# Third sums merged with the first stage's output, the gate as weight side, and work moved beside a sort

## The edit

`first_gnn_out` and the third `static_sums` become one stage, `last_sums`. Counts now lie by destination tile: the first four tiles in the memory of `xr`, the other 21 in the room behind it. As tiles of counts have been used, x is loaded over the first four and the skipped part over the next five; GpSimd adds the bias to the latter, VectorE adds both, and TensorE turns and multiplies finished tiles in groups of up to three between the aggregations from tile 16 on. The clearing of `results` moves to the second pass. In both routings the gate matrix is loaded as weights and four tiles (500 columns) stream through it; the 8 x 500 result is copied by ScalarE and turned back by tile. In the sort the pieces of work begin at round 3 of 18 and end before the last round, and `both` is stored in five parts.

```diff
 # sort_edges
-                move(sp, g.both, both, both_out)
+                    move(sp, g.both[:, :, m * CHUNK:(m + 1) * CHUNK, :], both[:, :, m * CHUNK:(m + 1) * CHUNK, :], both_out)
...
-                slots, pieces = (J - 1) * T // STRETCH, 2 * len(TWOS) + T
+                FROM, TILL = 3, J - 1
+                slots, pieces = (TILL - FROM) * T // STRETCH, 2 * len(TWOS) + T
...
-                        while j > 0 and d % STRETCH == 0 and begun * slots < pieces * ((j - 1) * (T // STRETCH) + d // STRETCH + 1):
+                        slot = (j - FROM) * (T // STRETCH) + d // STRETCH
+                        while d % STRETCH == 0 and begun < pieces and begun * slots < pieces * (slot + 1):
 # build_blocks
-                    nc.scalar.copy(g.counts[:, bass.ds(s, 1), lo:lo + k * P].rearrange("p a (u e) -> p (a u) e", e=P),
+                    counts, at = (g.counts, BASES[j] - FIRST) if j else (g.first_counts, 0)
+                    nc.scalar.copy(counts[:, at:at + k, bass.ds(s, 1), :].rearrange("p u a e -> p u (a e)"),
 # last_sums, in place of first_gnn_out
+    RING, FROM = 4, 16
+    begun = lambda k: 0 if k < FROM else min(3 * (k - FROM + 1), k - 1)
+    tiles = lambda k: range(begun(k - 1), begun(k))
...
+                sp.wait_ge(aggregated, FIRST)
+                for c in range(NM):
+                    move(sp, xr[:, part(c), :], g.x.rearrange("(t p) d -> p t d", p=P)[:, part(c), :], x_in[c])
+                sp.wait_ge(aggregated, FIRST + 5)
+                for c in range(NM):
+                    move(sp, skip[:, part(c), :], g.skip[:, part(c), :], skip_in[c])
...
+                    pool.wait_ge(skip_in[c], 32)
+                    nc.gpsimd.tensor_tensor(skip[:, part(c), :], skip[:, part(c), :],
+                                            ba[:, None, :].to_broadcast([P, FEW, D]), ALU.add).then_inc(skipped, 1)
...
+                def turn_and_multiply(first, last):
+                    for q in range(first, last):
+                        turn(q)
+                        if q > first:
+                            multiply(q - 1)
+                    multiply(last - 1)
+                for k in range(T):
+                    if k >= 2:
+                        pe.wait_ge(agg_read, k - 1)
+                    for s in range(T):
+                        mm = nc.tensor.matmul(p_agg[k % 2][0:P, 0:3 * C0], counts_of(g, k)[:, s, :],
+                                              now[:, s, :, :].rearrange("p k c -> p (k c)"),
+                                              start=(s == 0), stop=(s == T - 1))
+                    mm.then_inc(aggregated, 1)
...
+                    if begun(k) > begun(k - 1):
+                        turn_and_multiply(begun(k - 1), begun(k))
+                turn_and_multiply(begun(T - 1), T)
...
+                for k in range(T):
+                    update(k, k % 2)
+                    for q in tiles(k):
+                        while bases * FEW <= q:
+                            base(bases)
+                            bases += 1
+                        add(q)
 # route_first (route_second alike)
+                def turn_back(q):
+                    pe.wait_ge(gate_read, q + 1)
+                    t0, k = QUADS[q]
+                    for t in range(t0, t0 + k):
+                        mm = nc.tensor.transpose(p_gate[0:P, t * NE:(t + 1) * NE], by_gate[:, t * P:(t + 1) * P],
+                                                 g.ident[0:NE, 0:NE])
+                    mm.then_inc(gated, 1)
...
-                    for t in range(t0, t0 + k):
-                        for f in range(F):
-                            mm = nc.tensor.matmul(p_gate[0:P, t * NE:(t + 1) * NE], xT[:, f, t * P:(t + 1) * P],
-                                                  gate[:, f, :], start=(f == 0), stop=(f == F - 1))
-                    mm.then_inc(gated, 1)
+                    for f in range(F):
+                        mm = nc.tensor.matmul(p_by_gate[0:NE, 0:k * P], gate[:, f, :], xT[:, f, t0 * P:(t0 + k) * P],
+                                              start=(f == 0), stop=(f == F - 1))
+                    mm.then_inc(gate_done, 1)
+                    if q >= 1:
+                        turn_back(q - 1)
```

More of the change, by code:

```diff
@@ L649 @@
 NG = len(GROUPS)
+FIRST = GROUPS[0]
 EPS = 1e-5
@@ L1049, in clear_rows, with counts_of @@
     pool.wait_ge(done, -(-n // 10) * 16)
+def counts_of(g, d):
+    return g.first_counts[:, d] if d < FIRST else g.counts[:, d - FIRST]
 def static_sums(nc, g, i):
-    go_on = i < 2
     now, after = g.parts[i % 2], g.parts[(i + 1) % 2]
@@ L1071, in over_tiles @@
         def over_tiles(body):
-            for d in range(T + 3 if go_on else T):
+            for d in range(T + 3):
                 body(d, d % 2)
@@ L1118, in body @@
                         aggregate(d, b)
-                    if go_on and within(d - 2):
+                    if within(d - 2):
                         multiply(d - 2, b)
-                    if go_on and within(d - 1):
+                    if within(d - 1):
                         turn(d - 1, 1 - b)
@@ L1162, in update @@
                     dve.wait_ge(before_relu, d + 1)
-                    if go_on and again(d):
+                    if again(d):
                         dve.wait_ge(h_turned, d - 1)
[L1165 to L1169, removed]
+                    V.tensor_scalar_max(h_now[:, b, :], summed[:, b, 1, :], 0.0).then_inc(h_ready, 1)
                 def split(n, b):
@@ L1187, in body @@
                         update(d, b)
-                    if go_on and within(d - 3):
+                    if within(d - 3):
                         split(d - 3, 1 - b)
@@ L1192, in _, with last_sums @@
                 dve.wait_ge(h_ready, T)
-def first_gnn_out(nc, g):
+def last_sums(nc, g):
+    RING, FROM = 4, 16
+    now = g.parts[0]
+    xr, skip = g.xr, g.room[:, 0:2 * T * D].bitcast(F32).rearrange("p (t c) -> p t c", t=T)
     with stage(nc) as (ctx, sem):
         sb = lambda n, s, d: ctx.enter_context(nc.sbuf_tensor(unique(n), s, d))
[L1200 to L1208, removed]
+        ps = lambda n, k: [ctx.enter_context(nc.psum_tensor(unique(f"{n}{b}"), [128, 512], F32)) for b in range(k)]
+        summed, hT = sb("summed_l", [P, 2, 2, C0], F32), sb("hT_l", [C0, 2, P], F32)
+        wa, ba = sb("wa_l", [C0, D], F32), sb("ba_l", [P, D], F32)
+        p_agg, p_turn, p_out = ps("p_agg_l", 2), ps("p_turn_l", 2), ps("p_out_l", RING)
+        aggregated, agg_read, before_relu, h_ready = sem("aggregated_l"), sem("agg_read_l"), sem("before_relu_l"), sem("h_ready_l")
+        turned, turn_read, out_done, out_read = sem("turned_l"), sem("turn_read_l"), sem("out_done_l"), sem("out_read_l")
+        FEW = 5
+        NM = T // FEW
+        x_in, skip_in = [sem(f"x_in_l{m}") for m in range(NM)], [sem(f"skip_in_l{m}") for m in range(NM)]
+        wa_in, ba_in, skipped, based = sem("wa_in_l"), sem("ba_in_l"), sem("skipped_l"), sem("based_l")
+        row = lambda a, t: a[:, t, :]
+        part = lambda c: slice(FEW * c, FEW * (c + 1))
+        begun = lambda k: 0 if k < FROM else min(3 * (k - FROM + 1), k - 1)
+        tiles = lambda k: range(begun(k - 1), begun(k))
         with nc.Block() as block:
@@ L1213, in _ @@
                 sp.dma_start(wa[:], g.L0_gnn_W_aggr[0:C0, :]).then_inc(wa_in, 16)
-                for m in range(T // CHUNK):
-                    move(sp, skip[:, at(m), :], g.skip[:, at(m), :], skip_in[m])
+                sp.dma_start(ba[:], g.L0_gnn_b_aggr[None, :].to_broadcast([P, D])).then_inc(ba_in, 16)
+                sp.wait_ge(aggregated, FIRST)
+                for c in range(NM):
+                    move(sp, xr[:, part(c), :], g.x.rearrange("(t p) d -> p t d", p=P)[:, part(c), :], x_in[c])
@@ new lines, in _ @@
+                sp.wait_ge(aggregated, FIRST + 5)
+                for c in range(NM):
+                    move(sp, skip[:, part(c), :], g.skip[:, part(c), :], skip_in[c])
+            @block.gpsimd
+            def _(pool):
+                pool.wait_ge(ba_in, 16)
+                for c in range(NM):
+                    pool.wait_ge(skip_in[c], 32)
+                    nc.gpsimd.tensor_tensor(skip[:, part(c), :], skip[:, part(c), :],
+                                            ba[:, None, :].to_broadcast([P, FEW, D]), ALU.add).then_inc(skipped, 1)
@@ L1217, in _, with turn @@
             @block.tensor
             def _(pe):
[L1219 to L1228, removed]
+                def turn(q):
+                    pe.wait_ge(h_ready, q + 1)
+                    if q >= 2:
+                        pe.wait_ge(turn_read, q - 1)
+                    nc.tensor.transpose(p_turn[q % 2][0:C0, 0:P], row(g.h, q), g.ident[0:P, 0:P]).then_inc(turned, 1)
@@ new lines, in multiply @@
+                def multiply(q):
+                    pe.wait_ge(turn_read, q + 1)
+                    if q >= RING:
+                        pe.wait_ge(out_read, q - RING + 1)
```

(60 more changed lines are left out.)

66 lines of the change are left out of this document (46 added, 20 removed).

## What the kernel has to compute

```
# first graph network, on layernorm(x); 64 features are convolved, the rest is skipped over
for i in range(3):
    x_static = relu(gcn_conv(x_static, src, dst, W_static[i], b_static[i]))
ew = gelu(x @ W1 + b1) @ W2 + b2
x_dyn_agg = segment_sum(x_conv[dst] * ew[src], src)
out = concat([x_static + x_dyn_agg, x_skip]) @ W_aggr + b_aggr     # x + out goes on
# routing of both expert layers, on layernorm(x)
logits = xn @ gate_w + gate_b      # 8 experts, the best one or the best two
```

## Baseline

| what | value |
|---|---|
| median time | 2112.64 us |
| profiled execution: time, span | 2112.6 us, 2110.9 us |
| TensorE, VectorE, ScalarE, GpSimd busy | 82%, 45%, 24%, 17% |
| sort's rounds, 63 to 145 us: TensorE and VectorE busy, clock | 72.00 us, 80.49 us, 1.00 |
| just ahead of them, 43 to 63 us: TensorE busy, clock | 8.50 us, 0.51 |
| end of the sort, 145 to 162 us: DMA share | 0.41 |
| output of the first stage, 682 to 730 us: TensorE busy, DMA share | 18.28 us, 0.59 |
| first routing, 752 to 783 us: TensorE busy, clock | 29.56 us, 0.50 |
| second routing, 1729 to 1765 us: TensorE busy, clock | 31.21 us, 0.50 |

### Its profile

One profiled execution on the slowest core, in us unless ns is written; L12 is line 12 of the kernel. 1 busy time (PEld: TensorE's weight loads), 2 busy tenths in 40 slices (PEclk: granted clock), 3 DMA queues, 4 the chain that ended last, 5 costly groups with the idle time before them and its releaser, 6 DMA issues. The chain is left out here.

```text
span 2110.9 us, 31267 instructions
## 1 busy us (share of the span) xinstructions
PE 1723.6 (82%) x10491; PEld 1224.4 (58%) x10491; DVE 949.7 (45%) x2140; ACT 506.1 (24%) x1181; POOL 358.3 (17%) x444
## 2 busy tenths in 40 slices
PE   3779999949889366999849999999999615799990
PEld 2668999948879263666524445555444315466660
DVE  8888999966664453445550001110100455233334
ACT  3437888851110011221120000000000101222220
POOL 0103333311000003332100000000000000455550
PEclk7999999979999657999969999999999855999995
DMA  4023444430001541333096534445655070122226
GB/s 80 25 67 117 136 139 139 137 110 2 2 2 62 125 161 50 112 97 100 10 225 162 152 102 108 112 112 139 174 149 152 0 220 25 45 57 58 59 50 183
DMA packets 117678, 208.83 MB, mean 99 GB/s; under 512 B 31659, under 2 KB 93534, under 8 KB 117063
## 3 DMA queue, kind: packets, MB, share of 16 engines
q1 hardware_dynamic: 83860, 174.59, 29.9%
q0 software_dynamic: 25056, 23.92, 4.3%
q10 hardware_dynamic: 8650, 8.87, 1.7%
HBM read 141.46 MB, written 68.19 MB: 99 GB/s over the span
## 5 line engine op out<-in xcount | busy, mean ns | idle before, releaser
L2040 PE MATMUL bank_w<-strips_w,room_w 125*128 125x500 f32 (+1 forms) x700 | 268.9, 546 | 19.2 <-POOL strips_w L1925 17.2
L2040 PE MATMUL bank_w<-strips_w,later_w 125*128 125x500 f32 (+1 forms) x700 | 264.1, 539 | 3.2 <-DVE aggT_w L2103 1.6
L2040 PEld LDWEIGHTS bank_w<-strips_w,room_w 125*128 125x128 f32 x700 | 128.4, 193 | 161.9 <-issue 161.5
L2040 PEld LDWEIGHTS bank_w<-strips_w,later_w 125*128 125x128 f32 x700 | 126.3, 191 | 141.4 <-issue 139.5
L815 DVE TENSOR_TENSOR hot_b<-hot_b,marks 125x1512 bf16<-125x1512 bf16 (+1 forms) x175 | 151.0, 863 | 23.1 <-DVE hot_b L808 0.8
L908 PE MATMUL p_cw<-hot_b 125*125 125x252 bf16 x625 | 152.0, 279 | 6.0 <-ACT counts L859 1.9
L911 PE MATMUL p_cw<-hot_b 125*125 125x126 bf16 x1250 | 151.0, 221 | 0.0
L911 PEld LDWEIGHTS p_cw<-hot_b 125*125 125x125 bf16 x1250 | 145.6, 139 | 0.0
L1098 PE MATMUL p_agg<-xparts,counts 125*125 125x192 bf16 x1250 | 111.0, 251 | 35.3 <-PEq L63 35.3
L844 POOL COPY degs_now<-marks 125x16 bf16 (+3 forms) x175 | 90.0, 515 | 275.2 <-PE p_cw L911 192.8
L1098 PEld LDWEIGHTS p_agg<-xparts,counts 125*125 125x125 bf16 x1250 | 109.3, 141 | 35.6 <-issue 35.6
(11 more groups left out here) (416 smaller groups left out, 2679.0 us busy)
## 6 DMA issues: line engine op xcount, KB each, us to landing
strips_w<-weights_dram SPq DMA_DIRECT2D x50, 875.0 KB
strips_w<-weights_dram SPq DMA_DIRECT2D x50, 492.2 KB
weights_dram<-h SPq DMA_DIRECT2D x100, 218.8 KB
w_first<-in_L_ffn_w_dram SPq DMA_DIRECT2D x16, 1024.0 KB
weights_dram<-h SPq DMA_DIRECT2D x75, 164.1 KB
w_all<-in_L_ffn_W_dram SPq DMA_DIRECT2D x16, 512.0 KB
y_u<-results_dram SPq DMA_DIRECT2D x10, 560.0 KB
strips_w<-weights_dram SPq DMA_DIRECT2D x50, 101.6 KB
```

Source lines behind the costliest of these rows:

```text
L2040: mm = nc.tensor.matmul(bank[2 * c + f][:, 0:k * P], rows[:, s, f * 128:(f + 1) * 128], strips[:, n % RING, lo:lo + k * P], start=(s == 0) ...
```

## A guess before measuring

Three stretches, each set by something else: the output stage mostly by loads of x and skip, the sort by TensorE after the change. Savings of 27, 10 and 4 us sum to 41 off 2112.6, giving 2071 us, range 2048 to 2088.

## Measured

Run time went down by 1.7%.

| | before | after |
|---|---|---|
| median (four runs each, side by side) | 2111.19 us | 2075.62 us |
| lowest to highest | 2106.35 to 2116.4 | 2070.71 to 2077.22 |
| ratio, 95% interval | | 0.9827 [0.9802, 0.9852] |
| span of the profiled execution | 2110.9 us | 2074.0 us |
| mean granted clock | 0.898 | 0.918 |

The account below looks back on a forecast made before the run.

Parts of the forecast that it names:

- the merged pass and output stage: Third pass's sums with the output stage: ends near 709 us instead of 735.8, 27 us saved, the main term.
- the two routings: Gate products of both routings: fewer, wider products and perhaps a higher clock, taken as 5 us each, 10 in all.
- the sort: Sort stage: storing both earlier uses 5.49 us idle at its end, 4 us saved; VectorE's vanished 7.95 us stall counted as nothing.
- the early loads: Merged stage: loads of x and skip, 6.4 MB, start after 4 and 9 of 25 tiles, near 640 and 650 us.
- 0.49 us per tile for a turn and product: Merged stage: new turns and products cost as much per tile as the second pass's small product and turn.
- 2.23 stood: Merged stage: a tile's 25 aggregations take 2.23 us, as in the second pass; with 0.49, 68 us of TensorE.
- waiting on skip and GpSimd's addition: Merged stage: about 5 us of waits for the first skip piece and its addition on GpSimd.
- 2 us per routing at the half clock: Routings at clock 0.50: some 0.6 us saved on each of six quads, less a 1.5 us tail.
- up to 12 if wider products lifted the clock: Routings: if the wider products lift TensorE's clock, up to 12 us saved in each.
- the two 500-column f32 products at about 1.9 us: Routings at clock 0.50: two products sized from eight turns that stream 1000 columns in 1.91 us per quad.
- the later and denser pieces: Sort: TensorE gets 3.64 pieces per round in place of 3 and becomes the limit; nothing counted.
- a half clock beside the sort: Rival in the sort: TensorE's 72 us take 144, 62 us more, for 2133 us; slower was given 0.03.

## Afterwards

### Why the prediction was right, and where its terms were off

The forecast was 2071 us with a range of 2048 to 2088, from three terms: 27 us for the merged pass and output stage, 10 for the two routings, 4 for the sort. Measured: 2075.62 us, 35.6 us (1.7%) faster, 2111.19 before.

**The main cause is the merged stage.** From the third pass's first aggregation to the layer norm, the time fell from 107.95 to 83.39 us: 24.6 of the 35.6. Two parts of the change carry it, and they were taken out one after the other. With the loads of x and skip, and the turns and products, all left until after the pass, the stretch took 126.30 us and the kernel 2117.89, slower than before: TensorE waited 36.20 us for data and then went at a clock of 0.50. With the loads early and the products still after the pass it took 102.83 us (kernel 2093.76). So early loads are worth 23.5 us, and putting each group of turns and products between dense aggregations 19.4 more. Of the 23.5, some 10.6 are not the transfers: VectorE's five additions of x and skip took 17.73 us beside GpSimd's work when the loads came late, and 7.09 when they came early.

The forecast had counted on the early loads; that the interleaving would also keep the clock up was not in it. Behind the pass, a tile's turn, copy and product took 1.49 us at a clock of 0.50, but 0.85 for the first tiles, still near the full clock; between the aggregations it takes 0.84. So the place makes a tile no cheaper by itself: what it saves is the half clock and a wait. When VectorE's additions were moved so that the wait of 4.19 us was gone from that tail, the stretch took 98.83 us, 4.0 less, and the clock still fell to 0.50 soon after the pass. For the clock alone, an estimate from these rows is twenty tiles at 1.49 instead of 0.85 us, 12.8 of the 15.4 us left. In the pass, with 25 bf16 aggregations before every three tiles, the clock stays at 1.00 from 680 us on.

**The sum of the merged stage was near, its terms were not.** The forecast took 0.49 us per tile for a turn and product, as in the second pass. That term was mis-sized: the product there has 64 columns and took 0.43 us, the new one has 256 and took 0.69. Groups of three cost 2.53 us each, 0.84 a tile, nearly all of it TensorE's own work by the profile (one wait of 0.24 us for ScalarE's copy in a group); for 25 tiles that is 21 us where 12 stood. The aggregations took 2.08 us a tile at the full clock (24.91 for twelve) where 2.23 stood, 4 us less in all. The forecast of 5 us for waiting on skip and GpSimd's addition had the right size by luck, for the mechanism was another: no TensorE instruction waited for a load itself. GpSimd's five additions, 14.25 us in all, stretched VectorE's operations on two SBUF tiles from 0.28 and 0.22 to as much as 2.8 us, and the pass waited for those. With the additions left out (and the output bias with them) the stretch took 78.47 us: 4.9 us less. The Trainium skill, "SBUF — State Buffer", section "Who interferes with whom", says that a VectorE instruction with two SBUF inputs contends with a GpSimd instruction that reads SBUF, that tensor_reduce never does on this chip, and that DMA never contends with a compute engine. The trace agrees: the reductions, which read PSUM here, kept 0.34 to 0.36 us throughout, and without the additions, the same loads disturbed nothing.

**Routing: 14 us where 10 were forecast, for one of its two reasons only.** The forecast saw 2 us per routing at the half clock, and up to 12 if wider products lifted the clock, and took 5 between the two. For the first it had put the two 500-column f32 products at about 1.9 us, by the columns of the turns. That step failed: at the half clock they took 3.43 us from start to start, and the eight old products that they replace 3.23, so at that clock nothing would be saved, and the turns back would be extra. At the full clock they took 1.78. By these rows the whole gain, 8.0 and 5.9 us, is the clock's: a quad went from 4.93 us at 0.50 to 3.30 at 1.00. With the eight old products put back behind the new ones, a quad did more work than before and still took 4.52 us at 1.00, and the old products themselves 1.91 us in place of 3.38. The second routing's first products still ran at 0.50, 3.43 us where those of the first routing took 1.88; that is 1.6 of the 2.1 us between the two gains.

**Sort: 1.6 us lost where 4 were forecast as saved.** The early store of `both` was right: the wait ahead of the block stage's first VectorE operation fell from 5.49 to 1.58 us, and with the store in parts but the old spacing of the pieces that operation came 4.2 us sooner than before. The failing step is that the forecast counted nothing for the later and denser pieces. VectorE's waits for TensorE during the rounds went from one of 7.9 us to ten that sum to 12.9. Another 2.8 us come from one VectorE operation of 4.58 us in place of 1.80: a GpSimd operation that before fell into the long wait now ran beside it. The rounds end 8.7 us later; 3.2 of that comes back at the wait ahead of the marks. With the old spacing the stretch ended 5.8 us sooner, at 157.48 instead of 163.27, so the re-spacing alone explains the miss.

**The rival, a half clock beside the sort, didn't come**: the clock over the rounds, 63 to 154 us, was 0.97.

The terms measure 24.6 + 13.9 − 1.6 = 36.9; the stretches without explained differences add +1.6, −4.1 and +2.5, together 0, which gives the spans' 36.9. Of the −4.1, between logits and the second layer norm, 2.9 are spells at the half clock that the profile before had in unchanged products of the second graph network; the rest is not explained. That the total came near the forecast 41 is partly luck: the routings' 3.9 us above their term hid most of the 5.6 that the sort fell short of its own.

### What to carry to other kernels

A thin chain (small product, copy, turn) that stood behind a dense pass lost the clock here: 1.49 us a tile in place of 0.85. Put it between the dense products, and load what its buffers must be drained into early enough, for without those loads the interleaving has nowhere to go. Before valuing a rewritten product by its columns, look at the clock of the stretch: here the same f32 work was no cheaper at either clock, and what paid was that with the wider form the clock was up. When filling idle slots beside a bound engine, price each piece against the waits it makes later, not against the idle time it fills: VectorE lost 12.9 us in ten short waits where one of 7.9 had been. And when an engine's wait goes, look at what used to run in it.

### What the runs showed of the hardware that was not expected

- TensorE's busy time does not tell its clock. With the turns and f32 products of the output alone it was 26.59 of 27 us busy at 0.50, without a wait for VectorE ahead; in the second routing before the change 27.00 of 27 at 0.50; with six bf16 matmuls of the aggregation added per tile 39.30 of 40 busy at 0.51 in the profiled run. With 500-column f32 products in the stream it was 1.00 behind the routings' first quads. The Trainium skill, "TensorE: Matmul & The Clock Gate", section "What's actually happening", says that the clock follows how busy the engine has recently been; by the profile's busy time, these runs do not bear that out.
- The same program can have two outcomes some 20 us apart. With the six added matmuls two of ten runs took 2088.0 and 2090.6 us, at a higher mean clock, and the others 2107.0 to 2117.2. What decides it was not found.
- The same wait can end either way. In unchanged products of the second graph network, a wait of 1.99 us was followed by 9.53 us for 24 instructions in the profile before (clock 0.83 over 10 us), and by 7.83 us for as many, at 1.00, in the profile after.
- An f32 product of 500 columns takes 0.89 us at the full clock (1.78 for two) and 1.72 at the half; eight turns of 125 columns, together as many columns as two such products, take 1.00 at the full clock.
